# Expert weights with consecutive rows on a partition, in a top-2 expert layer on one core

## What was changed

Partition p holds rows 2p and 2p + 1 of W1, and rows 8p to 8p + 7 of W2, where before it held rows p, p + 128, ... . To match, the transpose takes every second column of the rows, and the first product takes every eighth column of W1 as one chunk of units. The first biases are fetched in that order by the DMA; their transpose on TensorE and its copy are gone.

```diff
--- before.py
+++ after.py
@@ -239,7 +239,6 @@
         z_cols = sb("z_cols", [P, 5, NB])
         wr_cols = sb("wr_cols", [P, DC, E])
         br_row = sb("br_row", [P, E])
-        b1_rows = sb("b1_rows", [E * FC, P])
         b1_cols_t = sb("b1_cols", [P, E * FC])
         b1_cols = b1_cols_t[:].rearrange("p (e f) -> p e f", e=E)
         route = sb("route", [P, 8, NBLK])
@@ -535,7 +534,6 @@
                 if n == NG + 2:
                     for (what, i), s in zip(ROUTE_PLAN[4:13], (1, 2, 3, 4, 5, 6, 7, 8, 10)):
                         at[s].append((what, i, 0))
-                    at[11].append(("turn_b1", 0, 1))
                 if n == NG + 3:
                     at[11].append(("turn_z", 1, 1))
             return plan
@@ -728,13 +726,13 @@
                 if t >= SLOTS:
                     sp.wait_ge(h_made, t - SLOTS + 1)
                 sp.dma_start(w1_slot[t % SLOTS], w1[bass.ds(expert_of(t), 1)].squeeze(0)
-                             .rearrange("(c p) f -> p c f", p=P)).then_inc(w1_in[t % SLOTS], 16)
+                             .rearrange("(p c) f -> p c f", p=P)).then_inc(w1_in[t % SLOTS], 16)
 
             def load_w2(t):
                 if t >= SLOTS:
                     sp.wait_ge(y_made, t - SLOTS + 1)
                 sp.dma_start(w2_slot[t % SLOTS], w2[bass.ds(expert_of(t), 1)].squeeze(0)
-                             .rearrange("(f p) d -> p f d", p=P)).then_inc(w2_in[t % SLOTS], 16)
+                             .rearrange("(p f) d -> p f d", p=P)).then_inc(w2_in[t % SLOTS], 16)
 
             def load_x(t):
                 if t >= SLOTS:
@@ -1088,7 +1086,7 @@
                 act.dma_start(z_cols[:, i], z.unsqueeze(0).broadcast_to([P, NB])).then_inc(weights_in, 16)
             act.dma_start(wr_cols[:], wr.rearrange("(c p) e -> p c e", p=P)).then_inc(weights_in, 16)
             act.dma_start(br_row[:], br.unsqueeze(0).broadcast_to([P, E])).then_inc(weights_in, 16)
-            act.dma_start(b1_rows[:], b1.rearrange("e (f p) -> (e f) p", p=P)).then_inc(weights_in, 16)
+            act.dma_start(b1_cols, b1.rearrange("e (p f) -> p e f", p=P)).then_inc(weights_in, 16)
             act.dma_start(wo_rows[0:DH], wo).then_inc(weights_in, 16)
             act.dma_start(wo_rows[DH:DH + 1], bo.unsqueeze(0)).then_inc(weights_in, 16)
             def hat(k, part):
@@ -1437,8 +1435,6 @@
                     own = chosen[:, b * SB * E:(b + 1) * SB * E]
                     t_.matmul(bank[:, 0:SB * E], const("before"), own, start=True, stop=True)
                     ins = t_.matmul(bank[:, SB * E:2 * SB * E], const("ones"), own, start=True, stop=True)
-                elif what == "turn_b1":
-                    ins = t_.transpose(bank[:, 0:E * FC], b1_rows[:], const("identity")[0:E * FC, 0:E * FC])
                 ins.then_inc(max_scored, 1)
 
             def weighted(n, s):
@@ -1507,7 +1503,8 @@
                 pe.wait_ge(x_in[u], (n + 1) * 16)
                 pe.wait_ge(x_t_ready, t) if not isinstance(t, int) or t else None
                 for c in range(DC):
-                    ins = t_.transpose(banks[2][:, c * P:(c + 1) * P], x_tile[u][:, 2 + c * P:2 + (c + 1) * P], ident)
+                    columns = x_tile[u][:, 2:2 + D].rearrange("p (q c) -> p c q", c=DC)[:, c]
+                    ins = t_.transpose(banks[2][:, c * P:(c + 1) * P], columns, ident)
                 ins.then_inc(x_turned, 1)
 
             def first_product(t, u, n, banked=None):
@@ -1520,7 +1517,7 @@
                 for f in range(FC):
                     for c in range(DC):
                         ins = t_.matmul(banks[first + f // 4][:, (f % 4) * P:(f % 4 + 1) * P],
-                                        w1_slot[u][:, c, f * P:(f + 1) * P], x_t[:, c], start=c == 0, stop=c == DC - 1)
+                                        w1_slot[u][:, c].rearrange("p (q f) -> p f q", f=FC)[:, f], x_t[:, c], start=c == 0, stop=c == DC - 1)
                 ins.then_inc(h_made, 1)
 
             def second_product(t, u, n):
@@ -1906,8 +1903,6 @@
                     weigh(b)
                     if b == 0:
                         early_tiles()
-                elif what == "turn_b1":
-                    v.tensor_copy(b1_cols.rearrange("p e f -> p (e f)"), bank[:, 0:E * FC]).then_inc(max_read, 1)
 
             def react(b, i):
 
```

## The program it belongs to

```python
flat_x = x.reshape(-1, D)                        # 2048 rows of 256
logits = flat_x @ W_router + b_router
top_vals, top_idx = jax.lax.top_k(logits, 2)     # of 8 experts
...
for e in range(8):
    h = jax.nn.relu(flat_x @ W1[e] + b1[e])      # W1[e] 256 x 1024
    y = h @ W2[e] + b2[e]                        # W2[e] 1024 x 256
    final_output = final_output + y * w[:, None] # w: weight of the router, 0 if not chosen
```

## Where the time went without the edit

| what | value |
|---|---|
| profiled execution, span on the chip | 935.7 us |
| times of three runs | 946.37, 934.48, 944.18 us |
| TensorE products, busy | 698.5 us (75%) |
| TensorE weight loads, busy | 482.0 us (52%) |
| DMA | 136207 packets, 216.15 MB, mean 231 GB/s |
| loads of expert weights | 78 of 1024 KB, median 7.6 us from issue to landing |

### One profiled run, no edit

One profiled execution on the slowest core, in us unless ns is written; L12 is line 12 of the kernel. 1 busy time (PEld: TensorE's weight loads), 2 busy tenths in 40 slices (PEclk: granted clock), 3 DMA queues, 4 the chain that ended last, 5 costly groups with the idle time before them and its releaser, 6 DMA issues.

```text
span 935.7 us, 14536 instructions
## 1 busy us (share of the span) xinstructions
PE 698.5 (75%) x4531; PEld 482.0 (52%) x4531; DVE 456.1 (49%) x1005; ACT 364.1 (39%) x920; POOL 330.6 (35%) x324
## 2 busy tenths in 40 slices
PE   0440222377688889888999988999869999999992
PEld 0330111143333333523335433788859999999992
DVE  6436565558467675586777873446311122111220
ACT  0122333274467745356474567302103222322220
POOL 1114454486888933211131116212521111111222
PEclk9876555596799999999999999899879999999997
DMA  6999788699843303999901004868869999999972
GB/s 210 308 287 317 269 296 287 231 306 343 258 169 119 109 19 127 302 301 295 373 2 47 1 2 137 286 220 255 270 215 295 330 331 319 281 351 379 359 215 22
DMA packets 136207, 216.15 MB, mean 231 GB/s; under 512 B 10357, under 2 KB 102058, under 8 KB 135978
## 3 DMA queue, kind: packets, MB, share of 16 engines
q1 hardware_dynamic: 114808, 150.78, 48.9%
q0 software_dynamic: 16784, 61.51, 21.1%
q10 hardware_dynamic: 4546, 3.08, 1.1%
HBM read 160.87 MB, written 56.37 MB: 232 GB/s over the span
## 4 chain that ended last, share of the span: by engine, by line
DMA 35%; PE 25%; DVE 17%; issue 10%; POOL 8%; ACT 3%; SPq 1%; POOLq 1%; DVEq 0%; ACTq 0%
DMA results<-arena,home 12%; DMA result<-arena,home 10%; DVE arena L1751 7%; PE psum L1460 6%; PE psum L1286 5%; PE psum L1474 3%; DMA arena<-table,tap_col 3%; DMA table<-arena 3%; POOL pairs_x L1034 3%; PE psum L1522 2%; DMA arena<-qk_rows 2%; POOL arena L891 2%; PE psum L1299 2%; PE psum L1420 2%; DMA qk_rows<-arena 1%
## 5 line engine op out<-in xcount | busy, mean ns | idle before, releaser
L1206 ACT ACTIVATE arena<-psum 128x512 f32<-128x512 f32 (+3 forms) x384 | 170.5, 491 | 129.2 <-PE psum L1474 93.9
L1751 DVE TENSOR_REDUCE arena<-psum 128x2 f32<-128x1024 f32 (+2 forms) x192 | 176.1, 955 | 64.0 <-PE psum L1292 49.9
L1256 ACT ACTIVATE arena<-psum,b_cols 128x128 f32<-128x128 f32 x312 | 84.9, 383 | 233.8 <-PE psum L1522 230.3
L1522 PE MATMUL psum<-arena 128*128 128x128 f32 x1248 | 152.5, 283 | 6.2 <-issue 3.6
L1522 PEld LDWEIGHTS psum<-arena 128*128 128x128 f32 x1248 | 151.3, 199 | 9.0 <-issue 7.4
L1531 PE MATMUL psum<-arena 128*128 128x256 f32 x624 | 144.1, 385 | 8.0 <-DVE arena L2081 8.0
L1531 PEld LDWEIGHTS psum<-arena 128*128 128x128 f32 x624 | 117.4, 193 | 24.0 <-issue 9.1
L1286 PE MATMUL psum<-arena 96*128 96x512 bf16 (+3 forms) x384 | 108.6, 350 | 26.3 <-DVE arena L1751 15.2
L1474 PE MATMUL psum<-arena 99*128 99x512 bf16 (+3 forms) x384 | 111.0, 335 | 14.6 <-ACT arena L1206 8.9
L2077 DVE TENSOR_TENSOR arena<-psum,arena 128x256 f32<-128x256 f32 x39 | 16.6, 425 | 155.5 <-PE psum L1531 72.6
L1460 PE MATMUL psum<-arena 128*32 128x512 f32 (+3 forms) x768 | 85.3, 517 | 4.0 <-POOL arena L1009 3.4
(11 more groups left out here) (213 smaller groups left out, 925.3 us busy)
## 6 DMA issues: line engine op xcount, KB each, us to landing
arena<-L_ffn_W SPq DMA_DIRECT2D x78, 1024.0 KB, 7.6
pairs_x<-zeros SPq DMA_DIRECT2D x4, 4160.0 KB, 25.4
arena<-qk_rows SPq DMA_DIRECT2D x16, 768.0 KB, 10.6
table<-arena SPq DMA_DIRECT2D x20, 384.0 KB, 9.9
qk_rows<-arena SPq DMA_DIRECT2D x16, 384.0 KB, 5.4
arena<-pairs_x SPq DMA_DIRECT2D x39, 130.0 KB, 6.4
qk_rows<-arena SPq DMA_DIRECT2D x16, 256.0 KB, 5.7
padded<-arena SPq DMA_DIRECT2D x2, 1328.0 KB
```

What stands on the lines that cost most here:

```text
L1206: nc.scalar.activation(probs[at % 2][h][:, q0:512], banks[turn % SCORE_BANKS][:, q0:512], ACT.Exp, scale=DH ** -0.5).then_inc(exp_done, 1)
L1256: ins = nc.scalar.activation(hidden_t[k % SLOTS][:, f], banks[hidden_bank(k) + f // 4][:, (f % 4) * P:(f % 4 + 1) * P], ACT.Relu, bias=b1_ ...
L1522: ins = t_.matmul(banks[first + f // 4][:, (f % 4) * P:(f % 4 + 1) * P], w1_slot[u][:, c, f * P:(f + 1) * P], x_t[:, c], start=c == 0, sto ...
L1751: return v.reduce_max(part[:, 2 * pair:2 * pair + 2, qb], psum[:, first:first + 2, 0:keys], AX_X)
```

## Expected

The prediction took TensorE to set the loop's pace, with transfers following it. From 944 us it took off about 3 us of idle time for a less crowded DMA, giving 941 us, range 928 to 1088 us.

## On the chip

Change in run time: +14.2%.

The kernel with the change takes 1075.13 us (median of 4 runs, 1071.29 to 1076.86), against 941.43 us for the kernel before in the same comparison: 1.1421 times as long, 95% interval [1.1367, 1.1474]. It is slower by 134 us. Ratios and their intervals are worked out over fast runs alone, and so can differ a little from the quotient of two medians. The profiled execution has a span of 1073.5 us, and that of the kernel before one of 935.7.

The account below looks back on a forecast made before the run.

Parts of the forecast that it names:

- The first product as likeliest unchanged: Loop's first product, 3.73 us a tile: the 941 us sum has no term for slower loads at 32-byte steps.
- The slower load as the strongest way to the other side: First product's weight loads: twice as long adds up to 3.76 us per tile, 147 us, about 1090; slower by over 2%: 0.37.
- The pace of the loop: Loop from 715 us on: TensorE sets the pace, 7.24 us a tile, filled by two products and a short transpose.
- What the transfers give: TensorE idle from 600 us on: less crowded DMA returns a quarter of 11.6 us (8.0 and 3.6), about 3 us.
- The transposes by every second column as short: Transposes of the rows on TensorE: they read every second word, but are short; no size given.

## Afterwards

### Why the prediction was wrong

The main cause: the first product now reads its stationary operand, W1, in steps of 32 bytes, and its 32 weight loads take 7.69 us a tile in place of 3.76. With this one slice put back to adjacent columns, and all else of the change kept, the kernel took 944.52 us, 1.0031 times the kernel before (interval 0.9988 to 1.0074). With this one slice put into the kernel before, and nothing else, it took 1074.94 us, as the full change does (1075.13). In both, the hidden units meet rows of W2 of other units, with the same amount of work.

- **The first product as likeliest unchanged: this step failed.** The prediction saw that its loads now step by 32 bytes and that nothing was left to hide a slower load. Yet it summed the likeliest case, 941 us, with no term for the load, and gave 0.37 to slower. No row of the kernel before showed such a load; the runs show a first product of 7.67 us a tile in place of 3.73.
- **The slower load as the strongest way to the other side: the mechanism was right, the total somewhat high.** A load twice as long was to add up to 3.76 us on each of 39 tiles, 147 us, and to give 1090 us. The 32 loads took 7.69 / 3.76 = 2.05 times as long, and the first products grew by 148.9 us. But the slower pace also took away waits, for which the prediction had no term: idle time before first and second products fell by 8.0 us, and one second product that had followed such a wait ran 2.8 us shorter. With the slow slice alone put into the kernel before, these idle times fell to the same 2.7 and 3.5 us; with all else of the change and adjacent columns they stayed at 6.3 and 8.0. The profiled spans lie 137.8 us apart, the medians 134.
- **The pace of the loop: right, with a second limit close by.** The prediction said that TensorE sets it, a tile of 7.24 us filled by its two products and a transpose. TensorE was busy for 149.3 of the 150 us from 750 to 900 us in the kernel before, and for all of 750 to 1050 us in the changed one, so a longer first product went straight into the time. The prediction leaves out that the indirect DMAs which add the finished rows ran nearly level: they make up 12% and 10% of the span in the chain of work that ended last in the kernel before. In the changed kernel that chain has the first products with 28% and the second with 12%.
- **What the transfers give: too high, and small.** About 3 us were to come back from a less crowded DMA, as a quarter of two waits of 8.0 and 3.6 us. With adjacent columns and 8 KB runs these waits stood at 7.9 and 3.6 us, and the interval allows at best 0.1% less time, about 1 us. The transfers followed TensorE before and after, so fewer packets (23518 in place of 62231 from 600 us on, at the same slow pace) shortened nothing. The weights did land sooner, 4.8 us after issue in place of 7.6, but mostly because of the slower pace: with short runs and the slow first product they landed in 5.0 us.
- **The transposes by every second column as short: right.** They took 0.39 us a tile, against 0.38.

The Trainium skill, page TensorE: Matmul & The Clock Gate, section LDWEIGHTS (loading the stationary operand), puts a load at its number of columns divided by 1.2, in ns, an estimate of 107 ns for 128 columns. Adjacent columns come close, 3.76 / 32 = 118 ns between loads; columns 32 bytes apart do not, 7.69 / 32 = 240 ns. The Trainium skill, page SBUF — State Buffer, says in the section Door 1: The DMA port swizzle that SBUF has lines of 16 bytes and that reads run at full rate while at least two hit a line. Four steps of this one product bear that out in shape: 3.73 us with adjacent words, 3.92 at 8 bytes, 7.52 at 16 and 7.67 at 32. At 8 bytes, where two words share a line, 5% is still paid, so the measurement corrects "full rate" by that much. That the lines are the mechanism is not shown by these runs; that the jump lies between steps of 8 and 16 bytes is.

Not tried: a step of 12 bytes, which lies between the two; and adjacent stationary columns together with matching rows of W2 in a layout that keeps longer runs. The price of the runs found here, nothing that can be measured, leaves the second little to win.

### What to carry to other kernels

A layout that lengthens the runs of a transfer can change the step of whoever reads the tile, so price the reader first: where weight loads already run back to back with their products, a slower load goes into the time nearly in full (137.8 us of span for 148.9 us of first products here). In a product like this one, keep f32 stationary columns adjacent, or at most 8 bytes apart (3.92 us against 3.73 here); at 16 bytes it took 7.52 us. When the transfers wait for the engine, as the queue's waits said before the change, shorter landing times are no gain. Changing only the reading slice tells within one run which half of such a change costs.

### What the hardware showed unexpectedly

The step's price is a jump and not a slope: 8 bytes cost 5% of the first product, 16 bytes 102% (7.52 against 3.73 us) and 32 bytes 106%. In the transposes, with two loads a tile at a step of 8 bytes, the loads grew from 0.25 to 0.32 us in the run with an unslowed first product, while the products behind them stayed at 0.38 to 0.40 us.
